# Issuing the per-group loads of h from ScalarE at the end of a step instead of from the sync engine

**Profile.** The page is one execution under the profiler, slowest core; times in us unless marked ns, Lnnn a source line. Parts: engine busy times, 40 slices in busy tenths (PEclk is TensorE's granted clock), DMA queues, the critical chain, the costliest instruction groups (busy, mean ns, idle before and its releaser), DMA issues.

```text
span 2363.9 us, 39945 instructions
## 1 busy us (share of the span) xinstructions
PE 2292.0 (97%) x9796; PEld 1842.2 (78%) x9796; DVE 1829.3 (77%) x3564; ACT 1296.0 (55%) x2158; POOL 669.0 (28%) x792
## 2 busy tenths in 40 slices
PE   1799999999999999999999999999999999999999
PEld 0688888888888888888888888888888888888887
DVE  3587878777878788787878777878788787878776
ACT  1455555555555555555555555555555555555544
POOL 2323222222222232322323222323333222223210
PEclk9999999999999999999999999999999999999999
DMA  9899999999998989997777777786877777777762
GB/s 304 234 288 263 278 257 286 257 271 270 272 279 255 281 265 278 258 283 188 180 179 176 184 175 187 168 195 163 192 177 178 181 179 181 181 178 177 188 138 97
DMA packets 363628, 515.53 MB, mean 218 GB/s; under 512 B 22618, under 2 KB 223200, under 8 KB 362032
## 3 DMA queue, kind: packets, MB, share of 16 engines
q1 hardware_dynamic: 261664, 307.63, 50.0%
q0 software_dynamic: 43904, 102.79, 20.3%
q10 hardware_dynamic: 58032, 104.79, 12.1%
HBM read 361.34 MB, written 256.18 MB: 261 GB/s over the span
## 4 chain that ended last, share of the span: by engine, by line
PE 95%; DMA 3%; issue 1%; DVE 1%; ACT 0%; POOL 0%; SPq 0%; POOLq 0%; ACTq 0%; DVEq 0%
PE bank L764 46%; PE bank L750 46%; DMA h_all<-sums,put_now 2%; PE bank L735 2%; PE bank L736 2%; DMA nbr<-in_x_dram,src_now 0%; DMA dst_i<-in_dst_dram 0%; DVE ht_lo L639 0%; DVE nbr_lo L624 0%; DVE ht_f L632 0%; POOL put_now L367 0%; DVE bn_parts L661 0%; DVE y_mem L659 0%; ACT nbr_hi L441 0%; DVE r_lo L688 0%
## 5 line engine op out<-in xcount | busy, mean ns | idle before, releaser
L750 PE MATMUL bank<-ht_hi,w_hi 128*128 128x512 f32 (+1 forms) x1568 | 619.1, 395 | 22.5 <-DVE ht_lo L639 22.5
L750 PE MATMUL bank<-ht_lo,w_hi 128*128 128x512 f32 (+1 forms) x1568 | 621.4, 396 | 0.0
L750 PE MATMUL bank<-ht_hi,w_lo 128*128 128x512 f32 (+1 forms) x1568 | 620.6, 396 | 0.0
L764 PE MATMUL bank<-w_hi,r_lo 128*128 128x512 f32 x1564 | 619.9, 396 | 0.0
L764 PE MATMUL bank<-w_hi,r_hi 128*128 128x512 f32 x1564 | 619.0, 396 | 0.0
L764 PE MATMUL bank<-w_lo,r_hi 128*128 128x512 f32 x1564 | 618.8, 396 | 0.0
L475 ACT ACTIVATE relu_f<-bank,b_col 128x512 f32<-128x512 f32 (+1 forms) x392 | 269.4, 687 | 616.0 <-PE bank L750 615.9
L369 POOL DMA_INDIRECT h_all<-sums,put_now x196 | 343.5, 1753 | 495.9 <-ACT sums L447 406.4
L750 PEld LDWEIGHTS bank<-ht_hi,w_hi 128*128 128x128 f32 x1568 | 295.6, 189 | 95.3 <-issue 18.9
L750 PEld LDWEIGHTS bank<-ht_lo,w_hi 128*128 128x128 f32 x1568 | 295.3, 188 | 73.6
L750 PEld LDWEIGHTS bank<-ht_hi,w_lo 128*128 128x128 f32 x1568 | 295.6, 189 | 69.6
(11 more groups left out here) (82 smaller groups left out, 2078.4 us busy)
## 6 DMA issues: line engine op xcount, KB each, us to landing
out_dram<-o_mem ACTq DMA_DIRECT2D x390, 256.0 KB, 2.0
x_mem<-in_x_dram SPq DMA_DIRECT2D x97, 1024.0 KB, 5.8
h_blk<-h_all SPq DMA_DIRECT2D x388, 256.0 KB, 7.6
nbr<-in_x_dram,src_now POOLq DMA_INDIRECT x196, 5.0
h_all<-sums,put_now POOLq DMA_INDIRECT x196, 9.1
h_all<-in_x_dram SPq DMA_DIRECT2D x97, 11.4
y_mem<-in_L_gnn_W_dram ACTq DMA_DIRECT2D x4, 256.0 KB, 4.9
o_mem<-in_L_gnn_W_dram ACTq DMA_DIRECT2D x1, 1024.0 KB, 21.0
```

The costliest lines, as they stand in the source:

```text
L750: ins = nc.tensor.matmul(l1_ps[f % 2][:, skip:gw], w[:, k, f * P:(f + 1) * P], h[:, k, skip:gw], start=(t == 0 and k == 0), stop=(t == 2 a ...
L764: ins = nc.tensor.matmul(l2_ps[i][:], r[:, k, i * P:(i + 1) * P], w[:, k, :], start=(t == 0 and k == 0), stop=(t == 2 and k == kb_n - 1))
```

**Timings so far.**

| | before |
|---|---|
| time, median of 3 runs | 2364.79 us (2364.4 to 2366.61) |
| the profiled execution: its time / its span | 2365.62 us / 2363.9 us |
| TensorE matmul busy | 2292.0 us, 97% |
| VectorE busy | 1829.3 us, 77% |
| ScalarE busy | 1296.0 us, 55% |
| GpSimd busy | 669.0 us, 28% |
| mean granted TensorE clock | 0.997 of full speed |
| chain that ended last | PE 95%, DMA 3%, issue 1%, DVE 1% |
| loads of h, issue to landing, median over the span | 7.6 us |
| loads of x, issue to landing, median over the span | 5.8 us |

**Computes.**

```python
agg = jax.ops.segment_sum(x[src], dst, num_segments=x.shape[0])
h = x + agg
y = jax.nn.relu(h @ W1 + b1) @ W2 + b2
z = x + y
m = jnp.mean(z, axis=-1, keepdims=True)
v = jnp.var(z, axis=-1, keepdims=True)
out = (z - m) / jnp.sqrt(v + 1e-5)
```

**Modification.** The sync engine still loads h of groups 0 and 1, and all of x. From group 2 on the four loads of a group are issued by ScalarE, after its last quarter of the step, with the same two waits. ScalarE reads the base row of `h_all` once, before its loop.

```diff
+        def load_h(eng, h_base, group):
+            a, skip = group[1] % 2, skipped(group)
+            wait_apart(eng, (added, 16 * 2 * (number(group) + 1)), (turned, 2 * number(group) - 2))
+            for c in range(kb_n):
+                rows = h_all[bass.ds(h_base + (group_row(group) + skip), gw - skip), P * c:P * (c + 1)]
+                eng.dma_start(h_blk[a][Q * c:Q * (c + 1), skip // Q:gw // Q, :],
+                              rows.rearrange("(j b) d -> b j d", b=Q)).then_inc(h_in[a], 16)
...
             load_x((0, 0))
-            load_h((0, 0))
+            load_h(sp, h_base, (0, 0))
             load_x((0, 1))
-            load_h((0, 1))
+            load_h(sp, h_base, (0, 1))
...
                     wait_apart(sp, (y_done, count((plus(step, -2), TPG - 1))))
                     load_x(step)
-                ahead = plus(step, 2)
-                if group_exists(ahead):
-                    load_h(ahead)
...
             act.wait_ge(consts_in, 32)
+
+            act.wait_ge(flag_made, 2)
+            h_base = act.value_load(h_base_i[:], min_val=0, max_val=h_rows_n)
 
             def step_act(step):
...
                     if exists(tile):
                         spread_of(tile)
+                if group_exists(plus(step, 2)):
+                    load_h(act, h_base, plus(step, 2))
```

**After the run.** Slower: a run takes 11.5% more time than it did.

The changed kernel takes 2638.91 us (median of 4 runs, 2636.55 to 2639.47) against 2365.51 us in the same set (2364.4 to 2366.61): a ratio of 1.1154, 95% interval 1.114 to 1.1167, 273 us slower. Its profiled execution has a span of 2637.7 us.

A forecast was written before the change was run, and what follows sets the result against it. The PE bounds the kernel at 23.60 us a step; a loop of 18.4 + 0.2 + 2.1 + 6.1 to 7.7, taken as 27.4 us, replaces it. 96 x 3.8 = 365 us more gives 2730 us, 8 in 10 between 2600 and 2870.

The forecast's parts named there:

- closed loop: Transpose, VectorE's work to quarter 3's statistics, ScalarE's square root, loads, next transpose: 26.8 to 28.4 us against 23.60.
- the lost lead: Loads of h, issued 24 us before their group's first transpose, would be issued only from 1510.4, before the transpose at 1513.38.
- the landing: Last issue of h to its landing: 6.1 to 7.7 us, nearer the lower end, with x's load coming behind.
- the time until the last issue: Issuing the four loads of h on ScalarE, inside the loop: 2.1 us until the last issue.
- the path: First transpose through VectorE's work to the end of ScalarE's square root: 10.8, 7.2 and 0.4, together 18.4 us.
- the waits: Between ScalarE's square root and the issues of the loads of h: 0.2 us in the loop.
- the step to compare with: The step before the change, bounded by the PE, busy for all of its 23.60 us.
- VectorE's wait at the transpose: Loads landing at about 1519 to 1520 leave VectorE, which runs in order, standing still some 6 us at the transpose.
- The way out that was named: Idle time from transpose to square root closes up: 14 + 9 = 23 us, under 23.60, time stays 2365 us; within 0.2%: 0.04.
- ScalarE's 2.5 us of issues: ScalarE's time issuing the loads of h, 2.5 us, counted inside the loop's sum and not charged separately.

**Why the prediction was right in direction and too high in size.**

**What sets the time.** The prediction was slower, 2730 us (2600 to 2870), by a closed loop that replaces the PE as the limit. The time is 2638.91 us against 2365.51, inside that range, and the main cause is the lost lead: the four loads of a group were issued 24 us before their transpose, and now go out after the last square root of the step before, 7.5 us before it, so that VectorE, which works in order, waits for them in nearly every step (344.0 us in total, 17.7 before). Two runs show it. With the loads back on the sync engine, but held until the same square root, the kernel took 2647.58 us, so who issues hardly matters there. With the loads at the same place on ScalarE but for the group after, one step more of lead, it took 2430.83 us; in its second half, 1250 to 2300 us, it does 4501 matmuls where the kernel before does 4502 and the changed one 4022.

**The loop.** It was forecast from the kernel before: 18.4 us from the transpose to the end of the square root, 0.2 for waits, 2.1 until the last issue, 6.7 for its landing, 27.4 us in sum against a step of 23.60. The mean turn of the changed kernel, over 40 turns between 1250 and 2300 us, is 18.3, 0.1, 1.6 and 6.1: 26.1 us. The mean step of the kernel before is 23.3 us there, as 23.60 was one of its longer stretches. So the landing was 0.6 us too high, the time until the last issue 0.5, the path and the waits 0.1 each, and the step to compare with 0.3, which took part of the error back. Charged were 3.8 us a step; the runs show 26.1 - 23.3 = 2.8 us, and 96 x 2.8 = 269 of the 273 us. What missed is the size of these terms, above all the landing and the issues, not the mechanism.

**The landing.** It was taken between the least and the median landing of the kernel before, with the reason that the 1 MB load of x would come behind the loads of h instead of ahead of them. The reason holds: after the copies the median landing fell from 7.8 us, with the load of x issued just ahead (0.9 us in the turn read), to 4.7 us, with it issued behind. The slower pace is not the cause: in the run that issued the loads a quarter of a step earlier, the PE was at full pace and the loads of h, apart from that of x, landed in 4.9 us. The load of x isn't the only neighbour that matters: issued after quarter 0, at the same pace, the loads of h took 7.0 us, though the load of x, issued some 5 us ahead of them, landed in 5.2 us; in the turns read the scatter-add of the sums, a store and a gather were issued within 3 us of them. None of these neighbours was varied by itself. The loop also pays for the last of the four loads and not for the median one: from the last issue to the transpose it is 6.1 us in the mean. VectorE's wait at the transpose was forecast as some 6 us, and is 3.3 us in the mean turn. Forecast was the first turn from an undisturbed step; in the steady loop the work that VectorE does ahead of the transpose (a residual sum with its statistics, a bias) falls into the landing time and hides part of it.

**The way out that was named.** It said that the idle time in the path from transpose to square root would close up and bring the loop under 23.60 us. It hardly closed: the path is 18.3 us in the mean (18.0 and 18.6 in turn) where 18.4 was read from the kernel before. VectorE and ScalarE hand work to each other several times in it, and those gaps are part of the path.

**ScalarE's issuing.** The prediction put ScalarE's 2.5 us of issues inside the loop and charged nothing else for them. That was right here: with the sync engine issuing equally late the time was no better, 2647.58 us. It isn't right for every place. Issued after quarter 0, the loads held ScalarE for 5 to 8 us a step while copies of x were under way, and the kernel took 2513.35 us though the lead was long. With one step more of lead 65 us were left over, nearly all of it while copies ran: there ScalarE stood still for slow issues and until the sums had landed, which the sync engine had waited for before. How the 65 us divide between the two is open.

The Trainium skill, "DMA: Bandwidth & Descriptors", section "Rules for kernel authors", has the rule broken by the change: "Issue the DMA early, do compute, wait on its semaphore late". The 24 us of lead before, and the 208 us won back by a step more of it, agree. The same page, "Issuing engines are not separate DMA queues", says that starting DMAs on several engines only saves the sequencer the time to initiate them. The 2647.58 us of the late sync engine against 2638.91 us agree with that. It also says that this time is usually small beside the DMA; that holds for 0.38 us an issue after the copies, and not for a single issue of 4.59 us during them, in the run with one step more of lead.

**What to carry to other kernels.**

Where a load is issued counts by what the issuing engine must finish first: at the end of a step of compute in order, the load inherits the whole chain behind that point, and if its consumer comes at the start of the next step the chain closes into a loop. The lost lead cost this kernel 273 us in 2365. Add that loop up (consumer, its work up to the issue, issues, landing) and compare it with the engine that bounds the kernel; with the loop under it the loads cost this kernel nothing after the copies (4501 matmuls against 4502), over it every step pays the difference. An engine that only issues is the right place for loads that wait for other engines or go out beside heavy traffic, as in the kernel before its waits and slow issues held up no compute; on a compute engine take a place where the wait is over and the queues are quiet.

**What the runs showed of the hardware that was not expected.**

- An issue from an engine's queue can hold that engine for many times its usual time. With the loads of h issued by ScalarE after quarter 0, 3 to 5.5 us behind a 1 MB load and two 1 MB copies from the sync engine's queue, four issues took 5.98 us, and 5 to 8 us in nearly every step with copies; in the changed kernel, ahead of those copies, the four took 1.98 us. That the copies hold the issue is read from the order of events. In the run with a step more of lead the longest single issue of h took 7.97 us, and one of a store 6.52 us. In the kernel before single issues of up to 4.60 us were on the sync engine, which has no compute to hold up; the PE was 95% of the chain that ended last.
- Of two bursts close together the second lands later: after the copies the loads of h (4 x 256 KB) landed in 7.8 us in the median just behind the load of x and in 4.7 us ahead of it, and the load of x in 5.6 us and 7.1 us. In the run a quarter of a step earlier, with the two apart, they landed in 4.9 and 5.3 us.
